# One-hot products for eight instead of three tables, and sample pairs innermost in two tiles of a recommendation kernel

## The diff under test

The fields are put in another order (ids, W1, W2 and tables alike), so that the eight tables of 1,000 rows are the fields 1 to 8. In the late tiles these eight come from one-hot products, and 18 tables are gathered instead of 23. Ids of hot tables pass through three slots, one-hots through two buffers (the second one, the hot tables and `hot_feats` lie in `u_mem`, the memory of the folded weights, which is free once these have been transposed), products through one bank. One-hots 0 to 3 are made ahead of tile 1, 4 to 7 ahead of tile 2; the products stand after tile 0's fills, after its z, between tile 1's fills and its z, and after tile 1. In the late tiles ScalarE makes the whole of `blocks`, once all fields are there. And `pairs` and `blocks` get two neighbouring groups r as their innermost axis, so that TensorE reads every second element of them, and the writers write two adjacent elements.

```diff
-HOT = (0, 3, 8)
+ORDER = (2, 0, 3, 7, 8, 11, 12, 17, 23, 9, 13, 16, 18, 20, 24, 1, 4, 5, 6, 10, 14, 15, 19, 21, 22, 25)
+HOT = range(1, 9)
 HOT0 = 3
+HOT_SLOTS = 3
+HOT_BEFORE = (0, 4, 8)
...
-        pairs = [sb(f"pairs{h}", [P, RH, ALL_ROWS]) for h in range(HALVES)]
-        blocks = [sb(f"blocks{h}", [P, RH, COLS[0], Q]) for h in range(HALVES)]
+        pairs = [sb(f"pairs{h}", [P, RH // 2, ALL_ROWS, 2]) for h in range(HALVES)]
+        blocks = [sb(f"blocks{h}", [P, RH // 2, COLS[0], Q, 2]) for h in range(HALVES)]
...
+        one_hot = [sb("one_hot", [P, HOT_CHUNKS, Q * HOT_N])[:, :, :],
+                   u_flat[:, 0:HOT_CHUNKS * Q * HOT_N].rearrange("p (c n) -> p c n", c=HOT_CHUNKS)]
...
-        HOT_BANKS = (4, 6, 6)
+        hot_ps = banks[:, 6, 0:HOT_N]
...
+        def two(part):
+
+            return part.rearrange("p w (a b) -> p w a b", b=2)
...
             def make_one_hot(i):
                 if i == 0:
-                    dve.wait_ge(hot_ids_loaded[0], 16 * 2)
+                    dve.wait_ge(row_loaded, 16)
                 if i == 1:
-                    dve.wait_ge(hot_ids_loaded[1], 16 * (len(HOT) - 1))
-                if i:
-                    dve.wait_ge(hot_made, i)
+                    dve.wait_ge(bank_filled, TURNS)
+                if i >= 2:
+                    dve.wait_ge(hot_made, i - 1)
+                dve.wait_ge(hot_ids_loaded[i % HOT_SLOTS], 16 * (i // HOT_SLOTS + 1))
...
                 return dve.tensor_tensor(
-                    pairs[h][:, :, row:row + n].rearrange("p r w -> p w r"), feats_ps[:, bs, rs],
-                    feats[:, a:a + 1, rs].broadcast_to([P, n, RH]), ALU.mult)
+                    pairs[h][:, :, row:row + n, :].rearrange("p a w b -> p w a b"), two(feats_ps[:, bs, rs]),
+                    two(feats[:, a:a + 1, rs]).broadcast_to([P, n, RH // 2, 2]), ALU.mult)
...
-                if late:
-                    for i, f in enumerate(HOT):
-                        hot = hot_feats[:, i, bass.ds(g * (2 * R) + (t - HOT0) * R, R)]
-                        dve.tensor_copy(feats[:, f, :], hot)
-                        dve.tensor_copy(feats_ps[:, f, :], hot)
...
+                if late:
+                    hot = hot_feats[:, :, bass.ds(g * (2 * R) + (t - HOT0) * R, R)]
+                    dve.tensor_copy(feats[:, HOT.start:HOT.stop, :], hot)
+                    dve.tensor_copy(feats_ps[:, HOT.start:HOT.stop, :], hot).then_inc(feats_made[2], 1)
+                    half_free(0)
+                    dve.wait_ge(feats_made[2], g * 2 + (t + 1))
+                    make_rows(0, 2, columns=False)
+                    rows_of(0)
+                    make_rows(0, 0)
+                    rows_of(1)
+                    make_rows(0, 1)
+                    rows_of(3)
+                    make_rows(0, 3, columns=False).then_inc(pairs_made, 1)
+                    half_free(1)
+                    for n in (2, 0, 1, 3):
+                        last = make_rows(1, n, columns=False)
+                    last.then_inc(pairs_made, 1)
+                    return
...
-            make_one_hot(0)
...
             for t in range(1, HOT0):
-                if t < len(HOT):
-                    make_one_hot(t)
+                for i in range(HOT_BEFORE[t - 1], HOT_BEFORE[t]):
+                    make_one_hot(i)
                 tile(0, t)
...
-                                     pairs[h][:, r % RH, at_row:at_row + ROWS[c]],
-                                     blocks[h][:, r % RH, 0:COLS[c], :].rearrange("p c q -> p (c q)"),
+                                     pairs[h][:, r % RH // 2, at_row:at_row + ROWS[c], r % 2],
+                                     blocks[h][:, r % RH // 2, 0:COLS[c], :, r % 2].rearrange("p c q -> p (c q)"),
...
-            def tile(g, t):
+            def tile(g, t, hots=()):
...
                 hidden2(g, t - 1)
+                for i in hots:
+                    hot(i)
                 z(g, t)
...
                 pe.wait_ge(hot_ready, i + 1)
+                if i:
+                    pe.wait_ge(hot_kept, i)
...
             pe.wait_ge(u_kept, FIELDS)
-            hot(0)
...
             pe.wait_ge(dense_kept, len(DENSE_PARTS) - 1)
+            hot(0)
+            hot(1)
             dense_part(len(DENSE_PARTS) - 1)
             pe.wait_ge(weights_moved, 16 * (len(PACKS) + 1))
             z(0, 0)
             z_rest(0, 0)
+            hot(2)
+            hot(3)
             pe.wait_ge(top_loaded, 16 * 2)
-            for t in range(1, HOT0):
-                if t < len(HOT):
-                    hot(t)
-                tile(0, t)
+            tile(0, 1, hots=(4, 5))
+            hot(6)
+            hot(7)
+            tile(0, 2)
...
-            def make_blocks(g, t, halves=range(HALVES)):
+            def make_blocks(g, t, late=False):
 
                 act.wait_ge(upper_made, g * 2 + (t + 1))
-                for h in halves:
-                    columns(h, MID0, FIELDS).then_inc(blocks_made, 1)
+                if late:
+                    act.wait_ge(all_made, g * 2 + (t + 1))
+                for h in range(HALVES):
+                    columns(h, 0 if late else MID0, FIELDS).then_inc(blocks_made, 1)
...
+            keep_hot(0)
+            keep_hot(1)
             keep_dense(len(DENSE_PARTS) - 1)
+            keep_hot(2)
+            keep_hot(3)
             make_blocks(0, 1)
-            for t in range(1, HOT0):
-                if t < len(HOT):
-                    keep_hot(t)
-                tile(0, t)
+            tile(0, 1, hots=(4, 5, 6, 7), late=False)
+            tile(0, 2)
```

More of the change, by code:

```diff
@@ L56 @@
 HOT_CHUNKS = 8
+HOT_SLOTS = 3
+HOT_BEFORE = (0, 4, 8)
 GATHERED = [[f for f in fs if f not in HOT] for fs in GROUPS]
-assert HOT0 % 2 and all(fs == list(range(fs[0], fs[-1] + 1)) for fs in GATHERED) and len(HOT) <= HOT0
+assert sorted(ORDER) == list(range(FIELDS)) and HOT0 % 2 and not GATHERED[2] and GATHERED[3] == [0]
 def triangle(n, first=0):
@@ L203, in dlrm_tower @@
         ident = sb("ident", [P, P])
-        hot_idx = sb("hot_idx", [P, len(HOT), Q * HOT_N], I32)
+        hot_idx = sb("hot_idx", [P, HOT_SLOTS, Q * HOT_N], I32)
         row_sb = sb("row_sb", [P, HOT_CHUNKS])
-        hot_tables = [sb(f"hot_table{f}", [tables[f].shape[0] // HOT_CHUNKS, HOT_CHUNKS, K]) for f in HOT]
-        one_hot = sb("one_hot", [P, HOT_CHUNKS, Q * HOT_N])
-        hot_feats = sb("hot_feats", [P, len(HOT), HOT_N])
+        u_flat = u_mem[:, :, :].rearrange("p j u -> p (j u)")
+        one_hot = [sb("one_hot", [P, HOT_CHUNKS, Q * HOT_N])[:, :, :],
+                   u_flat[:, 0:HOT_CHUNKS * Q * HOT_N].rearrange("p (c n) -> p c n", c=HOT_CHUNKS)]
+        TABLES0 = HOT_CHUNKS * Q * HOT_N
+        HOT_FEATS0 = TABLES0 + len(HOT) * HOT_CHUNKS * K
+        hot_tables = u_flat[:, TABLES0:HOT_FEATS0].rearrange("p (f c k) -> p f c k", f=len(HOT), c=HOT_CHUNKS)
+        hot_feats = u_flat[:, HOT_FEATS0:HOT_FEATS0 + len(HOT) * HOT_N].rearrange("p (f n) -> p f n", f=len(HOT))
         vectors_sb = sb("vectors_sb", [P, 2 + TOP1 // P + 2 * (TOP2 // P)])
@@ L270, in dlrm_tower @@
         folds = sem("folds")
-        hot_ids_loaded = [sem("first_hot_ids_loaded"), sem("more_hot_ids_loaded")]
+        row_loaded = sem("row_loaded")
+        hot_ids_loaded = [sem(f"hot_ids_loaded{slot}") for slot in range(HOT_SLOTS)]
         hot_tables_loaded = sem("hot_tables_loaded")
@@ L318, in load_hot_ids @@
             def load_hot_ids(i):
-                sp.dma_start(hot_idx[:, i, :], hot_ids[i:i + 1, :].broadcast_to([P, Q * HOT_N])).then_inc(
-                    hot_ids_loaded[min(i, 1)], 16)
+                if i >= HOT_SLOTS:
+                    sp.wait_ge(hot_ready, i + 1 - HOT_SLOTS)
+                sp.dma_start(hot_idx[:, i % HOT_SLOTS, :],
+                             hot_ids[i:i + 1, :].broadcast_to([P, Q * HOT_N])).then_inc(
+                    hot_ids_loaded[i % HOT_SLOTS], 16)
             sp.dma_start(idx[0][:, :], ids[0:P, :]).then_inc(ids_loaded[0], 16)
@@ L329, in _ @@
                 if k == 1:
-                    sp.dma_start(row_sb[:, :], table_row).then_inc(hot_ids_loaded[0], 16)
+                    sp.dma_start(row_sb[:, :], table_row).then_inc(row_loaded, 16)
                     load_hot_ids(0)
@@ L336, in _ @@
             sp.dma_start(wt1_z[:, :, :], wt1[0:2 * H, :].rearrange("(l h) n -> h l n", l=2)).then_inc(top_loaded, 16)
-            for i in range(1, len(HOT)):
+            for i in range(1, HOT_SLOTS):
                 load_hot_ids(i)
-            for i, f in enumerate(HOT):
-                sp.dma_start(hot_tables[i][:, :, :],
-                             tables[f].rearrange("(p c) k -> p c k", c=HOT_CHUNKS)).then_inc(
-                                 hot_tables_loaded, 16)
             sp.dma_start(wt2_sb[:, :, :], wt2.rearrange("(m h) n -> h m n", h=P)).then_inc(top_loaded, 16)
@@ L376, in _ @@
                          wr[0:REST_ROWS, REST_UNIT, :]).then_inc(weights_moved, 16)
-            for t in range(2):
```

(75 more changed lines are left out.)

## The program it belongs to

```python
e = stack([tbl_f[ids[:, f]] for f in range(26)], axis=1)      # [1024, 26, 32]
x1 = einsum('bik,bjk,hij->bhk', e, e, W1) + b1[None, :, None]  # W1 [128, 26, 26]
x2 = einsum('bik,bjk,hij->bhk', x1, e, W2) + b2[None, :, None] # W2 [128, 128, 26]
z = sum(concatenate([x1, x2], axis=1), axis=-1)                # [1024, 256]
h = concatenate([z, dense_ctx], axis=1)
h = maximum(h @ W_top1 + b_top1, 0)                            # 512 wide
h = maximum(h @ W_top2 + b_top2, 0)                            # 256 wide
y = h @ W_top3
```

## Baseline

| what | before |
|---|---|
| time, median of 3 runs | 290.86 us (288.88 to 291.48) |
| span of the profiled execution | 287.1 us |
| busy: TensorE | 249.1 us (87%) |
| busy: VectorE | 195.2 us (68%) |
| busy: ScalarE | 141.2 us (49%) |
| busy: GpSimd | 186.8 us (65%) |
| share of the chain that ended last: GpSimd gathers | 54% |
| TensorE's fills waiting for VectorE's pairs | 15.0 us, 4 times |
| first fill of tiles 0, 1, 2, 3 | 45.97, 74.99, 108.27, 140.34 us |
| first fill of tiles 4, 5, 6, 7 | 169.37, 196.59, 226.76, 255.18 us |
| end of tile 0's fills on TensorE | about 60.2 us |

### Profiler output for the unedited kernel

How to read it: one execution, slowest core, us unless ns; L and a number is a source line. 1 busy time by engine, 2 the same in 40 slices (tenths; PEclk the granted TensorE clock), 3 DMA queues, 4 the chain that set the end, 5 groups by cost and what they waited for, 6 DMA issues and landing times.

```text
span 287.1 us, 6274 instructions
## 1 busy us (share of the span) xinstructions
PE 249.1 (87%) x2233; PEld 230.1 (80%) x2233; DVE 195.2 (68%) x932; ACT 141.2 (49%) x264; POOL 186.8 (65%) x200
## 2 busy tenths in 40 slices
PE   1999765997899849998499989988998499999996
PEld 0465455997899839997499989987998499999996
DVE  3899859965994579609974799469808976694001
ACT  0777797474344442538135825563437235825402
POOL 6777777777777777777777777777777777300000
PEclk9999995999999986999779999999999689999999
DMA  5950011111101110111100210111011001100000
GB/s 142 356 174 12 14 17 35 21 32 35 17 13 30 34 18 14 17 31 33 16 14 16 45 23 15 26 38 16 14 29 33 14 14 14 43 3 0 18 21 3
DMA packets 13405, 10.45 MB, mean 36 GB/s; under 512 B 5370, under 2 KB 11955, under 8 KB 13381
## 3 DMA queue, kind: packets, MB, share of 16 engines
q1 hardware_dynamic: 7205, 6.97, 8.4%
q0 software_dynamic: 6176, 3.17, 7.1%
HBM read 7.84 MB, written 0.00 MB: 27 GB/s over the span
## 4 chain that ended last, share of the span: by engine, by line
POOL 54%; issue 18%; PE 17%; DMA 4%; DVE 3%; SPq 2%; ACT 0%; POOLq 0%
POOL rows L405 54%; PE banks L683 9%; PE banks L692 4%; DMA rows<-in_tbl,idx 2%; DVE pairs L488 2%; SPq L356 2%; DMA sums<-sums 1%; DVE blocks L504 1%; PE banks L718 1%; PE banks L726 1%; PE banks L719 1%; DMA idx<-in_ids 1%; PE banks L828 1%; PE banks L733 0%; PE banks L820 0%
## 5 line engine op out<-in xcount | busy, mean ns | idle before, releaser
L405 POOL DMA_INDIRECT rows<-in_tbl,idx x193 | 185.2, 960 | 59.6 <-issue 58.5
L683 PE MATMUL banks<-blocks,pairs 128*87 128x64 f32 (+1 forms) x1024 | 107.1, 270 | 20.8 <-DVE pairs L488 15.0
L683 PEld LDWEIGHTS banks<-blocks,pairs 128*87 128x87 f32 (+1 forms) x1024 | 105.4, 186 | 22.4 <-issue 22.2
L488 DVE TENSOR_TENSOR pairs<-banks,feats 128x176 f32<-128x176 f32 (+10 forms) x512 | 98.7, 314 | 2.0 <-PE banks L683 1.4
L874 ACT ACTIVATE sums<-banks 121x432 f32<-121x432 f32 (+1 forms) x96 | 52.0, 550 | 61.0 <-PE banks L683 61.0
L692 PE MATMUL banks<-sums,wr_mem 121*128 121x128 f32 (+3 forms) x560 | 66.2, 276 | 6.8 <-DMA sums<-sums 6.8
L692 PEld LDWEIGHTS banks<-sums,wr_mem 121*128 121x128 f32 (+3 forms) x560 | 63.8, 192 | 9.0 <-DMA sums<-sums 8.4
L856 ACT ACTIVATE blocks<-feats 32x272 f32<-32x272 f32 (+2 forms) x68 | 47.9, 704 | 13.5 <-DVE banks L480 12.6
L479 DVE STREAM_TRANSPOSE feats<-rows 128x352 f32<-128x352 f32 (+4 forms) x32 | 12.0, 374 | 52.6 <-DMA rows<-in_tbl,idx 52.6
L504 DVE COPY blocks<-banks 32x80 f32<-32x80 f32 (+1 forms) x112 | 31.8, 284 | 1.6
L670 PE MATMUL banks<-s,wr_mem 128*128 128x361 f32 x52 | 16.2, 473 | 0.0
(11 more groups left out here) (62 smaller groups left out, 147.3 us busy)
## 6 DMA issues: line engine op xcount, KB each, us to landing
rows<-in_tbl,idx POOLq DMA_INDIRECT x193, 2.4
wr_mem<-in_w_t SPq DMA_DIRECT2D x2, 832.0 KB, 7.7
hot_idx<-in_hot_ids SPq DMA_DIRECT2D x3, 320.0 KB, 8.4
sums<-sums SPq DMA_DIRECT2D x8, 102.5 KB
wt_z<-in_wt SPq DMA_DIRECT2D x1, 512.0 KB, 8.9
wt_sb<-in_wt SPq DMA_DIRECT2D x1, 512.0 KB, 10.4
cross<-sums SPq DMA_DIRECT2D x8, 49.5 KB
hot_table<-in_tbl SPq DMA_DIRECT2D x3, 125.0 KB
```

Source lines behind the costliest of these rows:

```text
L405: pool.indirect_dma_start(rows[t % 2][:, f * K:(f + 1) * K], None, tables[f], bass.IndirectOffsetOnAxis(ap=idx[t % 2][:, f:f + 1], axis=0) ...
L488: return dve.tensor_tensor(pairs[h][:, :, row:row + n].rearrange("p r w -> p w r"), feats_ps[:, bs, rs], feats[:, a:a + 1, rs].broadcast_t ...
L683: last = pe.matmul(banks[0:ROWS[c], RING[k % 3], (r - r0) * width:(r - r0 + 1) * width], pairs[h][:, r % RH, at_row:at_row + ROWS[c]], blo ...
```

## On the chip

The edit cost 1.2% of the run time.

| what | after |
|---|---|
| time, median of 4 runs | 293.79 us (292.2 to 296.64) |
| time of the kernel before beside it | 291.17 us (288.88 to 291.75) |
| ratio | 1.0123, 95% interval 1.0067 to 1.0179 |
| span of the profiled execution | 290.8 us |
| first fill of tiles 0, 1, 2, 3 | 47.89, 86.44, 125.36, 153.19 us |

The kernel became slower by 1.2%, by the ratio in the table. The ratio counts only executions in the fast state, so it is not the quotient of the two medians over all four, which is 1.009. The profiled execution of the kernel before was its fastest (288.88 us), so the two profiles lie 3.7 us of span apart, the medians 2.6 us.

What follows compares the result with a forecast made beforehand. GpSimd's gathers (28.7 us a tile) were taken to bound the kernel, TensorE (25.9) close behind; 17 us lost against 17 won gave 125 + 5 x 25.9 + 32 = 286.5 us of span; predicted time 289 us, range 281 to 297.

Steps and rivals of the forecast that it cites:

- The gathers set the pace; without 25 of them TensorE does.: Late tiles: GpSimd's gathers take 28.7 us a tile; with five fewer they need 22.5, and TensorE sets the pace at 25.9.
- Tile 1 starts at 85, tile 2 at 125: 17 us lost.: Before tile 3: one-hots waiting for products, then copies and products, start tile 1 at 85 not 75, tile 2 at 125 not 108.
- the 1 to 2 us that the forecast gave the new layout in the early tiles: Early tiles: writing two adjacent elements may make copies into blocks faster, priced at 1 to 2 us.
- VectorE's turns alone: Ahead of tiles 1 and 2: VectorE works in order, its one-hots waiting for TensorE's products behind the previous tile's fills; 17 us lost.
- 17 us are won back.: From tile 2 on: four late periods give back 4 x 2.8 = 11 us, and tile 2's shorter period 6 more.
- tile 2 by 1.9 us: Tile 2's period, 32 us before, falls to 26 as well, giving 6 us more.
- the four late periods: Late tiles: TensorE paces each at 25.9 us instead of 28.7, giving back 4 x 2.8 = 11 us.
- the end by 0.9: After the last tile's start: ends stay as they were, 32 us in the span sum.
- its sentence on the slower side: TensorE's reads at every second element: if costing 10% of 13 us of pair products a tile, eight tiles add 10 us: 299 us.
- the 2 us that the forecast named and did not add: After each longer TensorE wait, as at tile 2's start, a half-speed clock may cost 2 us.

## Review

### Why the kernel became slower, and where the prediction failed

**The main cause.** What the change adds ahead of tile 3 costs more than what it saves from there on. The profiles show both sides: tile 2 starts 17.1 us later than before, tile 3 12.9 us, tile 7 2.8 us, and the end lies 3.7 us later, so 13.4 us of the 17.1 are won back. The six tables 2 to 7 cost 17.2 us: without their one-hots and products the changed kernel took 276.55 us instead of 293.79; that kernel leaves out these tables' rows, and the loading of the ids of five of them. (The kernel before made three such tables, so the change adds five of these eight.) Tile 1 starts at 86.4 instead of 75.0 us and tile 2 at 125.4 instead of 108.3.

**Which engine.** TensorE's products of the extra tables, and ScalarE's blocks, which stand in its queue behind the copies of the products, are the longer of two queues. With VectorE's one-hots 2 to 7 and their waits taken away and the products kept, the kernel still took 292.4 us; with the products taken away and the one-hots kept, 284.7 us, against 276.55 us with neither. VectorE's queue is real but lies nearly all under the other. The products of the six tables and the waits for copies between them take 15.8 us on TensorE by themselves, about what they proved to be worth (292.4 - 276.55 = 15.9 us).

**"The gathers set the pace; without 25 of them TensorE does."** Right. A late tile went from 28.7 us to 26.2 (tiles 3 to 7: 153.19 to 257.93, a quarter of it), and TensorE no longer waits for pairs there.

**"Tile 1 starts at 85, tile 2 at 125: 17 us lost."** Right in size, in part by luck; measured 86.4 and 125.4. The forecast had the one-hots of tables 2 and 3 end at 70.6 us and put 14 us of copies and products behind them; they ended at 73.9, and the work behind took 12.3 us. They ended late because table 0's product began at 63.6 us and not at 60.2: tile 0's fills ended at 62.2, and then TensorE waited 1.4 us, by all signs for the DMA of the eight tables, which the forecast did not price.

For tile 2 the forecast put the end of tile 1's fills at 106 us and that of the one-hots at 111, where its own count for tile 1 (10.4 us from one to the other) would have given 116; measured were 101.0 and 113.0, and the work behind took 12.3 us. With the old layout put back in the changed kernel this work took about 13.4 us, so the 1 to 2 us that the forecast gave the new layout in the early tiles were about right.

The forecast gave the reason for the late starts as VectorE's turns alone. That was half the picture: it listed the products' 2.4 us each but did not follow TensorE's and ScalarE's queues, which ended within half a microsecond of VectorE's and were shown to be the stronger hold.

**"17 us are won back."** This is the step that failed. By starts of tiles, the forecast's sum was 125 + 5 x 25.9 + 32 = 286.5 us of span; measured were 125.4 + 27.8 (tile 2) + 4 x 26.2 (tiles 3 to 6) + 32.9 (tile 7) = 290.9, the profile's 290.8. From tile 2's start to the end the kernel won 13.4 us where the forecast had 17, so a kernel that was forecast a little faster, at 289 us, came out a little slower. Three terms were small: tile 2 by 1.9 us, the four late periods by 0.3 each, the end by 0.9. Two things make them up. First, TensorE reads pairs and blocks at every second element. The 96-instruction part of the fills takes 9.54 instead of 8.98 us and the 32-instruction part 3.25 instead of 3.06, 0.75 us in each of six tiles from tile 2 on, or 4.5 us; shorter waits for the sums' DMA (about 0.7 instead of 0.9 us a tile with the old layout in the changed kernel) hide part of that. The forecast knew this danger, put it at 10% in its sentence on the slower side, and left it out of the sum; it is 6%. Second, tile 2's first 32 instructions took 4.83 instead of 3.25 us: TensorE had just waited 2.75 us, and the granted clock over 125 to 131 us was 0.72. Ahead of tile 1 it had waited 2.66 us, and the clock stayed at 1.00. This was the 2 us that the forecast named and did not add; it came to 1.6.

The Trainium skill, in "SBUF — State Buffer", section "Door 1: The DMA port swizzle", says that SBUF has lines of 16 bytes, that consecutive accesses to one line get the full bandwidth if a line is hit at least twice, and that fp32 may therefore be strided for free up to four elements. By that rule TensorE's reads at every second element would have cost nothing; here they took 6% more, and with the old layout put back in the changed kernel the 96 instructions were at 8.98 us again. On writes the trace agrees: with two adjacent elements in place of a stride of 432 bytes, ScalarE's copies of 416 elements fell from 971 to 608 ns.

**The layout is not the cause of the loss, though it costs TensorE 6%.** With the old layout in the changed kernel the time was 294.5 us against 293.8, with the new layout in the kernel before 291.8 against 291.1. In the late tiles of the changed kernel TensorE's 0.75 us count, and in the ramp the shorter blocks and products of ScalarE and VectorE do; in sum neither kernel showed a difference that can be told from none. That the two cancel in the changed kernel is read from the lengths; its ramp with the old layout was profiled only in an execution of 298.2 us. The other parts of the change, the order of the fields and the whole of `blocks` by ScalarE in the late tiles, were not taken away by themselves; from tile 3 to the fills of tile 7 TensorE never waited for them.

**Why the saved gathers bring so little.** In the changed kernel with 23 gathers again, the time was 295.0 us, only 1.2 more. Since tile 3 starts 13 us late, even 23 gathers a tile, at 28.7 us, come close to TensorE only at tile 7, whose last table then arrived at 254.8 us and whose first fill stood at 258.1 instead of 257.9. The 25 gathers were worth having only with a short ramp: with two tables by one-hots and 18 gathers a tile, the kernel took 276.55 us, 14.6 under the kernel before, though without the rows of six tables. What a way to feed the eight tables without the long ramp would take was not tried, nor another order in which ScalarE makes its blocks before the copies.

### What to carry to other kernels

When a slow stream is relieved by work put in front of it, add up the front on every engine's queue, not only on the busiest one: here two queues ended within half a microsecond, and removing the one that had seemed the cause gave 1.4 of 17.2 us. The six products on TensorE, the engine that sets the pace afterwards, cost about their whole length. A stream that paces the steady part has slack as soon as the start is later, so a delay at the start and a saving in the stream pay for the same microseconds. A layout that helps two writers and hurts one reader is to be priced on the engine that sets the pace after the change, and its price belongs in the sum.

### What the runs showed of the hardware

- TensorE's reading of weights and moving fp32 data at every second element (8 bytes apart) took 9.54 instead of 8.98 us for 96 instructions, both at a granted clock of 1.00. The runs don't tell whether the weights or the moving data cost it.
- ScalarE's copies of 32 x 416 fp32 took 608 instead of 971 ns, and VectorE's products of 128 x 176 took 329 instead of 453 ns each, when they wrote two adjacent elements at a time. VectorE's products overlap: eleven in a row took 1.90 instead of 2.05 us, so the mean of one overstates the gain.
- Eight tables of 125 KB, issued over 4.8 us from 51.8 us on, seem to have been late (inferred: nothing else was outstanding). In the six profiled kernels that load all eight, table 0's product began between 63.1 and 65.2 us, whether tile 0's fills had ended at 59.4 or at 62.4 us; in the changed kernel the DMA engines were busy to 0.66 over 60 to 62 us and to 0.23 from the product's start on. In the kernel with the old layout TensorE had waited 5.8 us by then, the product ran in 4.49 us at a granted clock of 0.50, against 2.38 at 1.00. This wait was 0.9 to 5.8 us in these profiles; that it makes part of the spread of the times is a guess.
